# A vision-transformer layer on one core: second norms, router logits and weight conversions in another order

## The chip, the core and the metric

One NeuronCore of a Trainium2 chip runs the whole kernel in one launch. Its engines are TensorE (PE; PEld is its weight load), VectorE (DVE), ScalarE (ACT), GpSimd (POOL) and SyncE (SP, which here issues DMAs). The metric is the time of one execution on the device in microseconds (us), the median of several.

## The reference, cut to what matters

Eight images of 64x64 pixels become 256 tokens of 192 numbers each, plus one class token, 257 rows per image. Then:

```
h = h + ssm_convolution(layernorm(h))          # along the 257 positions, by Fourier transforms
x = layernorm(h)                               # the "second norm"
logits = x @ w_gate                            # 192 -> 8 experts
top 2 experts per row, softmax over the two
h = h + sum over the two: gate * (gelu(x @ w_fc[e]) @ w_proj[e])      # 192 -> 768 -> 192
```

The rows are sorted by expert in blocks of 128 rows (40 blocks), and each block runs through its expert's two matmuls.

## The kernel before

Each engine has one hand-written program; they meet in semaphores (`wait_ge`, `then_inc`), and each engine works strictly in the order written. The 2056 rows lie in 16 tiles of 128 positions (two halves `lt` of eight images `b`), plus one small tile for the last position of each image. The middle of the kernel works in four **pairs** `c` = 0 to 3 of images, four tiles each.

For a pair the order of the data is:

- PE `transform(c)`, DVE `products(c, f)` and PE `inverse(c)` (L1479, two halves of 8 matmuls each) give the convolution's output in two PSUM banks, `y_bank(c)`: 4 and 5 for pairs 0 to 2, 0 and 1 for pair 3.
- DVE `second_stats(c)` adds it to the residual `h` (L1094, semaphore `h2_ready`, two per pair), takes means and variances (L1098, L1102) and writes `veps` (L969). POOL `root(n)` makes the inverse root (L585). DVE `mean_times_root` (L1025) then signals `norm_ready`.
- ACT `second_norm(c)` writes the normed rows `xp` (four instructions, L795, `x_ready`) and their 16-bit high parts (L806, `xhigh_ready`). `xp` has room for two pairs, so pair `c` also waits for `xlow_ready` of pair `c - 2`: POOL's `x_low(k)` (L596, L597), the low parts.
- PE `turn_x(c)` (L1454, L1455) transposes the four tiles into PSUM banks 6 and 7. ACT `x_turned(c)` (L811, L812) copies them out. PE `logit_strips(c)` (L1463) multiplies by the router weights into bank 6, ACT `strips(c)` (L817) copies that, PE `logits_back(c)` (L1470) transposes it into bank 7, and DVE `pair_logits(c)` (L1109) copies the logits out (`lg_ready`).

All four pairs share banks 6 and 7, so `turn_x(c)` waits for `lg_ready` of the pair before it:

```
pe.wait_ge(x_ready, 4 * c + 4)
if c:
    pe.wait_ge(lg_ready, c)
    pe.wait_ge(strip_sb, c)
```

The last positions go their own way: PE `last_positions` (L1490), an ACT copy (L831), one matmul (L1513), then DVE `last_positions` (L1115 to L961). Their rows are transposed and multiplied last (PE L1521 to L1525, ACT L841, L842, DVE L1173).

When all logits are there, DVE picks the experts (from L1180), ranks and places the rows, and writes the index table `idx` (L1247). POOL's gathers (L609) fetch the rows of each block, and the expert loop starts: PE `turn_rows`, `up` (L1556), `turn_hidden`, `down`.

Between all of that the expert weights are turned into 16-bit high and low parts: 24 **pieces**, three per expert. ACT `high_parts` (L775) waits for the piece's load, DVE `low_parts` (L1053, `piece_low`) for the high part. Pieces 0 to 8 are made ahead of the loop, the others inside it at fixed blocks (`UNIT_SLOTS`: piece 15 at block 4). SP issues the loads of an expert's pieces when the buffer is free: expert 3's wait for `piece_low` 4, 5 and 6, expert 5's for 7, 8 and 9. In SP's order the stores of the base output `h` come behind expert 3's loads and the end of the last positions, then the store of the rows `x_rows` (which waits for the gates), then the loads of experts 4 to 7.

Of the kernel before, what the change touches and what calls it, by code (L numbers as in the profile page):

```python
# [31 lines left out]
ACT = mybir.ActivationFunctionType  # L32
AX = mybir.AxisListType

P = 128
# [143 lines left out]
def vit_layer(nc, t, out):  # L179

    with ExitStack() as ctx:
# [276 lines left out]
        def y_bank(c):  # L458
            return 4 if c < 3 else 0

        def root_tiles(a, n):

            if ROOTS[n] == "half":
                return a[:, 0:B]
            if ROOTS[n] == "last":
                return a[0:B, 2 * B:TILES]
            part, c = ROOTS[n]
            if part == "first":
                return a[:, B + 2 * c:B + 2 * c + 2]
            return a[:, 0:2 * B].rearrange("p (l b) -> p l b", l=2)[:, :, 2 * c:2 * c + 2]  # L470
# [166 lines left out]
        def _(act):  # L637
# [170 lines left out]
            def x_turned(c):  # L808

                act.wait_ge(xt_ps, c + 1)  # L810
                nc.scalar.activation(xt[:, 0, :], ps[:, 6, :], ACT.Copy)  # L811
                nc.scalar.activation(xt[0:D2, 1, :], ps[0:D2, 7, :], ACT.Copy).then_inc(xt_sb, 1)  # L812

            def strips(c):

                act.wait_ge(strip_ps, c + 1)
                nc.scalar.activation(lgt, ps[:, 6, 0:P], ACT.Copy).then_inc(strip_sb, 1)  # L817

# [4 lines left out]
            second_norm(0)  # L823
            x_turned(0)
            strips(0)
            second_norm(1)
            high_parts(3, 4, 5)
            x_turned(1)
            strips(1)
            act.wait_ge(parts_ps, 1)  # L830
            nc.scalar.activation(last_parts, ps[:, 2, 0:D], ACT.Copy).then_inc(parts_sb, 1)  # L831
            second_norm(2)
            x_turned(2)
            strips(2)
            high_parts(6, 7)
            second_norm(3)
            x_turned(3)
            strips(3)
            x_high(B // 2)
            act.wait_ge(xt_ps, B // 2 + 1)  # L840
# [22 lines left out]
        def _(dve):  # L863
# [242 lines left out]
            def pair_logits(c):  # L1106

                dve.wait_ge(logit_ps, c + 1)
                v.tensor_copy(lg[:, 0:2 * B].rearrange("p (l b) e -> p l b e", l=2)[:, :, 2 * c:2 * c + 2, :],  # L1109
                              ps[:, 7, 0:P].rearrange("p (l b e) -> p l b e", l=2, b=2)[..., 0:NE]).then_inc(lg_ready, 1)  # L1110

# [34 lines left out]
            mean_times_root(1, n1, norm_ready)  # L1146
            products(3, 1)
            pair_logits(0)
            low_parts(3)
            n2 = second_stats(2)  # L1150
            low_parts(4)
            mean_times_root(2, n2, norm_ready)
            low_parts(5)
            n3 = second_stats(3)
# [3 lines left out]
            pair_logits(2)  # L1158
            low_parts(6, 7)
            own.inc(v.memset(lg[:, 2 * B], 0.0))  # L1160
# [120 lines left out]

            low_parts(8)
            turned(0, 0)
# [15 lines left out]
        def _(pe):  # L1299
# [147 lines left out]
            def turn_x(c):  # L1447

                pe.wait_ge(x_ready, 4 * c + 4)
                if c:  # L1450
                    pe.wait_ge(lg_ready, c)
                    pe.wait_ge(strip_sb, c)
                for m in range(4):
                    nc.tensor.transpose(ps[:, 6, m * P:(m + 1) * P], xp[:, c % 2, m, 0:P], ident)  # L1454
                    ins = nc.tensor.transpose(ps[0:D2, 7, m * P:(m + 1) * P], xp[:, c % 2, m, P:D], ident)  # L1455
                ins.then_inc(xt_ps, 1)

            def logit_strips(c):

                pe.wait_ge(xt_sb, c + 1)  # L1460
                for k, (w, rows) in enumerate(((wga, P), (wgb, D2))):
                    for m in range(4):
                        ins = mm(ps[TA * m:TA * m + TA, 6, 0:P], lhsT=w[:, :], rhs=xt[0:rows, k, m * P:(m + 1) * P],  # L1463
                                 start=k == 0, stop=k == 1)
                ins.then_inc(strip_ps, 1)

            def logits_back(c):

                pe.wait_ge(strip_sb, c + 1)
                nc.tensor.transpose(ps[:, 7, 0:P], lgt, ident).then_inc(logit_ps, 1)  # L1470

            def inverse(c):

                pe.wait_ge(yhat_ready, 4 * c + 4)
                if 0 < c < 3:
                    pe.wait_ge(h2_ready, 2 * c)
                for lt in range(2):
                    for kt in range(KT):
                        ins = mm(ps[:, y_bank(c) + lt, 0:2 * D], lhsT=inv[:, kt, lt * P:(lt + 1) * P],  # L1479
                                 rhs=yhat[:, kt, 2 * c:2 * c + 2, :], start=kt == 0, stop=kt == KT - 1)  # L1480
                    ins.then_inc(y_ps, 1)
# [15 lines left out]
            pe.wait_ge(u00_ready, 1)  # L1497
            inverse(0)
            transform(2)
            inverse(1)  # L1500
            transform(3)
            turn_x(0)
            inverse(2)
            logit_strips(0)
            inverse(3)
            logits_back(0)
            turn_x(1)
            last_positions()
            logit_strips(1)
            logits_back(1)  # L1510
            turn_x(2)
            pe.wait_ge(parts_sb, 1)
# [145 lines left out]
```

## Time and profile before

| | us |
|---|---|
| median of 3 runs | 370.52 |
| lowest, highest of them | 369.17, 370.61 |
| the profiled execution's own time | 371.69 |
| its span | 369.9 |
| PE busy | 276.6 (75%) |
| DVE busy | 231.5 (63%) |
| POOL busy | 186.3 (50%) |
| ACT busy | 171.9 (46%) |
| chain that ended last, by engine | PE 62%, DVE 17%, ACT 9%, DMA 5%, issue 4%, POOL 1% |

Times in the text are microseconds from the start of the profiled span. "Idle before, releaser" is how long an engine sat still before an instruction and what ended that; "issue" means that the profile shows nothing that it waited for. The expert loop begins at about 187 us and runs to the end.

### The profile page before, as it was taken

The numbers are of one execution on the slowest core, as the hardware profiler recorded it, in microseconds if no ns is written. First come the engines' busy times: TensorE is split into PE (matmuls) and PEld (weight loads), VectorE is DVE, ScalarE is ACT, GpSimd is POOL, SyncE is SP. The second block draws the span as 40 slices with busy tenths as digits, with TensorE's granted clock in tenths as the row PEclk, the third lists the DMA queues.
The fourth block names the chain that finished last, engine by engine and source line by source line (L and its number), as shares of the span: only waits on it lengthen the run. The fifth ranks groups of instructions, "written<-read, shape, count | busy, mean of one in ns | idle before, by whom it ended". The sixth has DMA issues, their size and how long they took to land.

```text
span 369.9 us, 7094 instructions
## 1 busy us (share of the span) xinstructions
PE 276.6 (75%) x2334; PEld 207.4 (56%) x2334; DVE 231.5 (63%) x535; ACT 171.9 (46%) x269; POOL 186.3 (50%) x151
## 2 busy tenths in 40 slices
PE   0504965879999991521259888999999999999970
PEld 0403844757555551210236666887887887887850
DVE  4999965354899937559926988444544545445430
ACT  5957585325432173630007776444444444444420
POOL 3888888742001205300142666666666666666531
PEclk9975585999999997555558999999999999999996
DMA  5992370900414513507643831223233232241200
GB/s 138 314 306 71 86 272 7 345 15 12 138 29 122 149 40 111 171 1 240 174 121 89 233 57 27 43 40 58 39 47 56 33 50 49 33 59 23 25 8 0
DMA packets 22816, 35.46 MB, mean 96 GB/s; under 512 B 5351, under 2 KB 16093, under 8 KB 22783
## 3 DMA queue, kind: packets, MB, share of 16 engines
q1 hardware_dynamic: 13406, 26.77, 23.6%
q0 software_dynamic: 9088, 7.65, 13.3%
q10 hardware_dynamic: 288, 0.59, 0.5%
q8 instruction: 22, 0.36, 0.4%
q14 instruction: 12, 0.09, 0.1%
HBM read 29.40 MB, written 7.16 MB: 99 GB/s over the span
## 4 chain that ended last, share of the span: by engine, by line
PE 62%; DVE 17%; ACT 9%; DMA 5%; issue 4%; POOL 1%; POOLq 0%; DVEq 0%; SPq 0%
PE ps L1556 17%; PE ps L1571 10%; PE ps L1579 7%; PE ps L1479 6%; PE ps L1566 5%; PE ps L1439 4%; DVE wroom L1053 2%; DMA stage<-w_proj 2%; ACT wroom L656 2%; PE ps L1332 2%; PE ps L1548 2%; ACT wroom L667 2%; PE ps L1349 2%; PE ps L1317 2%; DVE sroom L1230 1%
## 5 line engine op out<-in xcount | busy, mean ns | idle before, releaser
L618 POOL DMA_INDIRECT out<-sroom,idx x40 | 63.4, 1586 | 57.8 <-DVE sroom L1271 37.0
L1556 PE MATMUL ps<-wroom,sroom 128*128 x400 | 74.3, 335 | 5.1 <-issue 3.1
L1278 DVE SCALAR_TENSOR_TENSOR sroom<-ps,wsc,sroom 128x768 f16<-128x768 f32 x40 | 40.7, 1018 | 42.1 <-ACT sroom L854 42.1
L609 POOL DMA_INDIRECT sroom<-x_rows,idx x40 | 46.0, 1151 | 35.5 <-DVE idx L1247 23.6
L854 ACT ACTIVATE sroom<-ps,wsc 128x768 f16<-128x768 f32 x40 | 36.0, 900 | 55.2 <-PE ps L1579 55.2
L851 ACT ACTIVATE sroom<-ps,wsc 128x768 f32<-128x768 f32 x40 | 35.9, 898 | 49.6 <-PE ps L1556 49.6
L1556 PEld LDWEIGHTS ps<-wroom,sroom 128*128 128x128 f16 x400 | 39.1, 100 | 30.0 <-issue 9.9
L578 POOL DMA_INDIRECT sroom<-px,id_sb x32 | 43.7, 1366 | 9.8 <-issue 9.8
L1571 PE MATMUL ps<-wroom,sroom 128*128 x480 | 46.5, 247 | 0.1
L585 POOL TENSOR_TENSOR rstd<-veps,mhalf 128x2 f32<-128x2 f32 (+3 forms) x11 | 10.4, 942 | 59.5 <-DVE veps L969 59.4
L1571 PEld LDWEIGHTS ps<-wroom,sroom 128*128 128x128 f16 x480 | 37.4, 98 | 3.1 <-issue 0.4
L1271 DVE TENSOR_SCALAR sroom<-ps,gate 128x192 f32<-128x192 f32 x40 | 16.7, 418 | 30.2 <-PE ps L1571 28.8
L1579 PE MATMUL ps<-cst,sroom 128*128 128x128 f32 x240 | 33.6, 277 | 1.4 <-ACT sroom L851 1.3
L1579 PEld LDWEIGHTS ps<-cst,sroom 128*128 128x128 f32 x240 | 26.8, 143 | 2.3 <-ACT sroom L851 2.3
L1566 PE MATMUL ps<-wroom,sroom 128*128 x240 | 26.6, 246 | 1.1 <-ACT sroom L854 1.1
L1439 PE MATMUL ps<-uroom,fwd_sb 128*128 128x384 f32 x64 | 21.5, 489 | 0.8 <-DVE sroom L1083 0.8
L1479 PE MATMUL ps<-sroom,inv_sb 128*128 128x384 f32 x64 | 21.4, 488 | 0.0
L1566 PEld LDWEIGHTS ps<-wroom,sroom 128*128 128x128 f16 x240 | 19.5, 98 | 1.7 <-issue 1.3
L1256 DVE COPY sroom<-ps 128x384 f16<-128x384 f16 x40 | 13.9, 349 | 6.9 <-PE ps L1548 6.9
L1439 PEld LDWEIGHTS ps<-uroom,fwd_sb 128*128 128x128 f32 x64 | 12.0, 190 | 9.7 <-DVE sroom L1083 1.4
L1548 PE MATMUL ps<-ident,sroom 128*128 128x128 f16 x120 | 13.6, 223 | 5.1 <-DMA sroom<-x_rows,idx 5.1
L1479 PEld LDWEIGHTS ps<-sroom,inv_sb 128*128 128x128 f32 x64 | 11.9, 190 | 8.2 <-issue 0.5
(272 smaller groups left out, 450.5 us busy)
## 6 DMA issues: line engine op xcount, KB each, us to landing
stage<-w_fc SPq DMA_DIRECT2D x5, 512.0 KB, 5.0
stage<-w_proj SPq DMA_DIRECT2D x5, 512.0 KB, 6.0
stage<-w_proj SPq DMA_DIRECT2D x4, 576.0 KB, 4.9
uroom<-w_fc SPq DMA_DIRECT2D x4, 512.0 KB, 8.0
uroom<-w_proj SPq DMA_DIRECT2D x4, 512.0 KB, 5.2
x_rows<-sroom SPq DMA_DIRECT2D x2, 800.0 KB
sroom<-w_fc SPq DMA_DIRECT2D x4, 384.0 KB, 3.2
sroom<-w_fc SPq DMA_DIRECT2D x8, 192.0 KB, 3.9
```

The lines of the kernel that those rows point to most:

```text
L578: nc.gpsimd.indirect_dma_start(raw0[:, half, g * B * 3:(g + 1) * B * 3], None, t["px0"], bass.IndirectOffsetOnAxis(ap=id0[:, half * GP + g ...
L609: nc.gpsimd.indirect_dma_start(xs[:, r, :], None, x_rows, bass.IndirectOffsetOnAxis(ap=idx[:, i:i + 1].bitcast(U32), axis=0), bounds_check ...
L618: nc.gpsimd.indirect_dma_start(out_rows, bass.IndirectOffsetOnAxis(ap=idx[:, i:i + 1].bitcast(U32), axis=0), o_sb[:, i % O_RING, :], None, ...
L851: nc.scalar.activation(hs[:, par].rearrange("p (k n) -> p k n", k=2), ps[:, 0:2, 0:H // 2], ACT.Gelu_apprx_tanh, scale=fc_back).then_inc(h ...
L854: nc.scalar.activation(hh[:, par].rearrange("p (k n) -> p k n", k=2), ps[:, 2:4, 0:H // 2], ACT.Copy, scale=h_scale).then_inc(hh_ready, 1)
L1278: v.scalar_tensor_tensor(out=hl[:, par].rearrange("p (k n) -> p k n", k=2), in0=ps[:, 2:4, 0:H // 2], scalar=h_scale, in1=hh[:, par].rearr ...
L1439: ins = mm(ps[:, 2 * f + k, 0:2 * D], lhsT=fwd[:, m, kt * P:(kt + 1) * P], rhs=u[:, m, 2 * c:2 * c + 2, :], start=m == 0, stop=m == 1)
L1479: ins = mm(ps[:, y_bank(c) + lt, 0:2 * D], lhsT=inv[:, kt, lt * P:(lt + 1) * P], rhs=yhat[:, kt, 2 * c:2 * c + 2, :], start=kt == 0, stop= ...
L1556: ins = mm(ps[:, half, 0:H // 2], lhsT=x3[:, par, x * P:(x + 1) * P], rhs=fc16[:, bass.ds(e * H + (w * N_FC + half * (H // 2)), H // 2)], ...
L1566: mm(ps[:, 5 + par, 0:D], lhsT=hh[:, par, k * P:(k + 1) * P], rhs=pj16[:, bass.ds(e * HT * D + (N_PJ + k * D), D)], start=k == 0, stop=False)
L1571: ins = mm(ps[:, 5 + par, 0:D], lhsT=hidden[:, par, k * P:(k + 1) * P], rhs=pj16[:, bass.ds(e * HT * D + k * D, D)], start=False, stop=k = ...
L1579: ins = nc.tensor.transpose(ps[:, 2 + k // 3, (k % 3) * P:(k % 3 + 1) * P], hs[:, par, k * P:(k + 1) * P], ident)
```

## The change

- Pairs 1 and 3 use PSUM banks 4 and 5 for their transposes, strips and logits instead of 6 and 7 (`x_bank`). `turn_x(1)` waits for pair 2's residual additions (`h2_ready` 6), `turn_x(2)` and `turn_x(3)` for the logit copy of the pair two before (`lg_ready` 1 and 2).
- PE: `inverse(3)` is cut in halves with `logits_back(0)` between them; `turn_x(2)` goes ahead of `logits_back(1)`.
- DVE: `second_stats(2)` goes ahead of `pair_logits(0)` and of all low parts; `low_parts(3, 4)` follow `mean_times_root(2)`, piece 5 follows `pair_logits(2)`, pieces 6 and 7 move from before the picks to just ahead of the expert loop.
- ACT: `second_norm(1)` ahead of `strips(0)`, `second_norm(2)` ahead of `x_turned(1)`, `high_parts(6, 7)` behind `strips(3)`.

```diff
+        def x_bank(c):
+            return 6 if c % 2 == 0 else 4
...
-                nc.scalar.activation(xt[:, 0, :], ps[:, 6, :], ACT.Copy)
-                nc.scalar.activation(xt[0:D2, 1, :], ps[0:D2, 7, :], ACT.Copy).then_inc(xt_sb, 1)
+                nc.scalar.activation(xt[:, 0, :], ps[:, x_bank(c), :], ACT.Copy)
+                nc.scalar.activation(xt[0:D2, 1, :], ps[0:D2, x_bank(c) + 1, :], ACT.Copy).then_inc(xt_sb, 1)
...
             x_turned(0)
+            second_norm(1)
             strips(0)
-            second_norm(1)
             high_parts(3, 4, 5)
+            second_norm(2)
             x_turned(1)
             strips(1)
             act.wait_ge(parts_ps, 1)
             nc.scalar.activation(last_parts, ps[:, 2, 0:D], ACT.Copy).then_inc(parts_sb, 1)
-            second_norm(2)
             x_turned(2)
             strips(2)
-            high_parts(6, 7)
             second_norm(3)
             x_turned(3)
             strips(3)
+            high_parts(6, 7)
             x_high(B // 2)
...
             products(3, 1)
+            n2 = second_stats(2)
             pair_logits(0)
-            low_parts(3)
-            n2 = second_stats(2)
-            low_parts(4)
             mean_times_root(2, n2, norm_ready)
-            low_parts(5)
+            low_parts(3, 4)
             n3 = second_stats(3)
             pair_logits(1)
             mean_times_root(3, n3, norm_ready)
             last_positions()
             pair_logits(2)
-            low_parts(6, 7)
+            low_parts(5)
...
-            low_parts(8)
+            low_parts(6, 7, 8)
             turned(0, 0)
...
                 pe.wait_ge(x_ready, 4 * c + 4)
-                if c:
-                    pe.wait_ge(lg_ready, c)
-                    pe.wait_ge(strip_sb, c)
+                if c == 1:
+                    pe.wait_ge(h2_ready, 6)
+                elif c:
+                    pe.wait_ge(lg_ready, c - 1)
...
-            inverse(3)
+            inverse(3, 0)
             logits_back(0)
+            inverse(3, 1)
             turn_x(1)
             last_positions()
             logit_strips(1)
+            turn_x(2)
             logits_back(1)
-            turn_x(2)
```

How the rows move, first on PE around the transposes of pair 2 (before; L1490 are the last positions, L1463 the strips of pair 1, L1470 the transpose back of pair 1, L1454 and L1455 the first transposes of pair 2):

```order
L1490 MATMUL ps<-sroom,cst 32x192 x16
L1463 MATMUL ps<-sroom,wga 32x128 [waits xt_sb]
L1463 MATMUL ps<-sroom,wga 32x128 x3
L1463 MATMUL ps<-sroom,wgb 32x128 x4
L1470 MATMUL ps<-cst,sroom 128x128 [waits strip_sb]
L1454 MATMUL ps<-cst,sroom 128x128 [waits strip_sb,lg_ready,x_ready]
L1455 MATMUL ps<-cst,sroom 64x128
```

and with the change (the same rows have lines L1492, L1465, L1456, L1457, L1472):

```order
L1492 MATMUL ps<-sroom,cst 32x192 x16
L1465 MATMUL ps<-sroom,wga 32x128 [waits xt_sb]
L1465 MATMUL ps<-sroom,wga 32x128 x3
L1465 MATMUL ps<-sroom,wgb 32x128 x4
L1456 MATMUL ps<-cst,sroom 128x128 [waits lg_ready,x_ready]
L1457 MATMUL ps<-cst,sroom 64x128
```

The transposes of pair 2 now stand ahead of the transpose back of pair 1, and wait neither for `strip_sb` nor for pair 1's logit copy.

On ACT from the strips of pair 1 to the norm of pair 3, before (L817 strips, L831 the copy of the last positions, L795 the norms, L806 the high parts of x, L811 and L812 the copies of the transposes, L775 weight pieces 6 and 7):

```order
L817 ACTIVATE sroom<-ps 128x128 [waits strip_ps]
L831 ACTIVATE stage<-ps 128x192 [waits parts_ps]
L795 ACTIVATE sroom<-hroom,nmr,rstd 128x192 [waits xlow_ready,norm_ready]
L795 ACTIVATE sroom<-hroom,nmr,rstd 128x192 x3
L806 ACTIVATE sroom<-sroom 128x2x2x192 [waits x_ready]
L811 ACTIVATE sroom<-ps 128x512 [waits xt_ps]
L812 ACTIVATE sroom<-ps 64x512
L817 ACTIVATE sroom<-ps 128x128 [waits strip_ps]
L775 ACTIVATE wroom<-uroom,wsc 128x768 [waits units_in3]
L775 ACTIVATE wroom<-uroom,wsc 128x768 [waits units_in4]
L795 ACTIVATE sroom<-hroom,nmr,rstd 128x192 [waits xlow_ready,norm_ready]
```

and with the change (L820, L835, L814, L815, L798):

```order
L820 ACTIVATE sroom<-ps 128x128 [waits strip_ps]
L835 ACTIVATE stage<-ps 128x192 [waits parts_ps]
L814 ACTIVATE sroom<-ps 128x512 [waits xt_ps]
L815 ACTIVATE sroom<-ps 64x512
L820 ACTIVATE sroom<-ps 128x128 [waits strip_ps]
L798 ACTIVATE sroom<-hroom,nmr,rstd 128x192 [waits xlow_ready,norm_ready]
L798 ACTIVATE sroom<-hroom,nmr,rstd 128x192 x3
```

The norm of pair 2 stands further ahead, and nothing is left between the strips of pair 2 and the norm of pair 3.

On DVE behind the last products, before (L1109 is the logit copy of pair 0, L1053 pieces 3 and 4, L1094 the additions of pair 2, L1098 and L1102 its statistics, L1025 the product for its norm):

```order
L1109 COPY lg<-ps 128x2x16 [waits logit_ps]
L1053 SCALAR_TENSOR_TENSOR wroom<-sroom,wsc,wroom 128x768 [waits piece_high]
L1094 TENSOR_TENSOR hroom<-hroom,ps 128x384 [waits y_ps] x2
L1098 BN_STATS stats<-hroom 128x6 [waits h2_ready]
L1098 BN_STATS stats<-hroom 128x6 x3
L1102 BN_AGGR mv<-stats 128x2 [waits vec_own]
L1102 BN_AGGR mv<-stats 128x2 x3
L969 TENSOR_SCALAR veps<-mv 128x2x2 [waits vec_own]
L1053 SCALAR_TENSOR_TENSOR wroom<-sroom,wsc,wroom 128x768 [waits piece_high]
L1025 SCALAR_TENSOR_TENSOR nmr<-mv,rstd 128x2x2 [waits rstd_ready]
```

and with the change (L1112, L1056, L1097, L1101, L1105, L1028):

```order
L1097 TENSOR_TENSOR hroom<-hroom,ps 128x384 [waits y_ps] x2
L1101 BN_STATS stats<-hroom 128x6 [waits h2_ready]
L1101 BN_STATS stats<-hroom 128x6 x3
L1105 BN_AGGR mv<-stats 128x2 [waits vec_own]
L1105 BN_AGGR mv<-stats 128x2 x3
L972 TENSOR_SCALAR veps<-mv 128x2x2 [waits vec_own]
L1112 COPY lg<-ps 128x2x16 [waits logit_ps]
L1028 SCALAR_TENSOR_TENSOR nmr<-mv,rstd 128x2x2 [waits rstd_ready]
L1056 SCALAR_TENSOR_TENSOR wroom<-sroom,wsc,wroom 128x768 [waits piece_high] x2
```

The additions and statistics of pair 2 no longer stand behind the logit copy of pair 0.

## Rows read from the trace of the kernel before

**Rows 1.** Chain of waits that ended last, 128 to 165 us (start us, us, what)
```profile
143.22 3.31 issue
```
**Rows 2.** Timeline of PE (start us, us, engine, line, op, out<-in, count [idle before <-releaser])
```profile
129.46 5.43 PE L1479 MATMUL ps<-sroom,inv_sb 128*128 128x384 f32 x16
...
135.33 0.30 PE L1454 MATMUL ps<-cst,sroom 128*128 128x128 f32 x1 [0.33 <-issue]
...
137.65 0.40 PE L1463 MATMUL ps<-sroom,wga 128*32 128x128 f32 x8
...
146.54 0.45 PE L1454 MATMUL ps<-cst,sroom 128*128 128x128 f32 x1 [7.41 <-issue]
...
154.67 0.48 PE L1454 MATMUL ps<-cst,sroom 128*128 128x128 f32 x1 [2.92 <-ACT sroom L795]
...
157.80 0.65 PE L1463 MATMUL ps<-sroom,wga 128*32 128x128 f32 x8 [1.16 <-ACT sroom L812]
...
188.85 3.38 PE L1556 MATMUL ps<-wroom,sroom 128*128 x10 [1.48 <-issue]
```
**Rows 3.** Timeline of DVE, 135 to 186 us
```profile
135.03 0.19 DVE L1109 COPY lg<-ps 128x32 f32<-128x32 f32 x1 [6.21 <-PE ps L1470]
...
136.07 1.01 DVE L1094 TENSOR_TENSOR hroom<-hroom,ps 128x384 f32<-128x384 f32 x2
...
138.70 0.17 DVE L969 TENSOR_SCALAR veps<-mv 128x4 f32<-128x4 f32 x1
...
141.24 2.38 DVE L1053 SCALAR_TENSOR_TENSOR wroom<-stage,wsc,wroom 128x1152 f16<-128x1152 f32 x1
...
146.25 0.18 DVE L1109 COPY lg<-ps 128x32 f32<-128x32 f32 x1
...
147.47 0.62 DVE L1025 SCALAR_TENSOR_TENSOR nmr<-mv,rstd 128x4 f32<-128x4 f32 x1 [1.04 <-POOL rstd L585]
...
152.18 1.93 DVE L1053 SCALAR_TENSOR_TENSOR wroom<-uroom,wsc,wroom 128x768 f16<-128x768 f32 x2
...
155.57 0.06 DVE L1169 MEMSET ohb<- 128x4 uint32 x1
...
161.60 0.30 DVE L1180 TENSOR_REDUCE rs<-lg 128x17 f32<-128x136 f32 x1
...
184.23 1.41 DVE L1053 SCALAR_TENSOR_TENSOR wroom<-uroom,wsc,wroom 128x1152 f16<-128x1152 f32 x1
```
**Rows 4.** Timeline of ACT, 136 to 211 us
```profile
136.43 0.60 ACT L811 ACTIVATE sroom<-ps 128x512 f32<-128x512 f32 x1 [1.14 <-PE ps L1455]
...
138.47 0.28 ACT L817 ACTIVATE sroom<-ps 128x128 f32<-128x128 f32 x1 [0.97 <-PE ps L1463]
...
152.77 1.85 ACT L795 ACTIVATE sroom<-hroom,nmr,rstd 128x192 f32<-128x192 f32 x4
...
156.68 0.60 ACT L811 ACTIVATE sroom<-ps 128x512 f32<-128x512 f32 x1 [1.18 <-PE ps L1455]
...
159.10 0.28 ACT L817 ACTIVATE sroom<-ps 128x128 f32<-128x128 f32 x1 [1.35 <-PE ps L1463]
...
160.62 0.18 ACT L841 ACTIVATE sroom<-ps 128x8 f32<-128x8 f32 x1 [1.00 <-PE ps L1522]
...
210.26 1.75 ACT L775 ACTIVATE wroom<-uroom,wsc 128x768 f16<-128x768 f32 x2
```
**Rows 5.** Timeline of POOL, 141 to 185 us
```profile
141.26 1.14 POOL L597 TENSOR_TENSOR sroom<-sroom 128x512 f16<-128x512 f32 x1
...
146.42 1.01 POOL L585 TENSOR_TENSOR rstd<-veps,mhalf 128x4 f32<-128x4 f32 x1 [4.02 <-DVE veps L969]
...
184.00 1.10 POOL L609 DMA_INDIRECT sroom<-x_rows,idx  x1 [23.62 <-DVE idx L1247]
```
**Rows 6.** Busy time by stretch: start:end, length, PE PEld DVE ACT POOL, PEclk, DMA share, GB/s
```profile
142.00:143.00 1.00, 0.00 (x0) 0.00 (x0) 1.00 (x1) 1.00 (x3) 0.41 (x1) 0.73 0.62 178
```
**Rows 7.** DMA issues, 85 to 225 us (line, count, KB each, median us to landing)
```profile
uroom<-w_fc SPq DMA_DIRECT2D x4, 192.0 KB, 6.3
```

More of the change, by code:

```diff
@@ L810, in x_turned @@
                 act.wait_ge(xt_ps, c + 1)
-                nc.scalar.activation(xt[:, 0, :], ps[:, 6, :], ACT.Copy)
-                nc.scalar.activation(xt[0:D2, 1, :], ps[0:D2, 7, :], ACT.Copy).then_inc(xt_sb, 1)
+                nc.scalar.activation(xt[:, 0, :], ps[:, x_bank(c), :], ACT.Copy)
+                nc.scalar.activation(xt[0:D2, 1, :], ps[0:D2, x_bank(c) + 1, :], ACT.Copy).then_inc(xt_sb, 1)
             def strips(c):
                 act.wait_ge(strip_ps, c + 1)
-                nc.scalar.activation(lgt, ps[:, 6, 0:P], ACT.Copy).then_inc(strip_sb, 1)
+                nc.scalar.activation(lgt, ps[:, x_bank(c), 0:P], ACT.Copy).then_inc(strip_sb, 1)
             for c in range(1, B // 2):
@@ L1109, in pair_logits @@
                 v.tensor_copy(lg[:, 0:2 * B].rearrange("p (l b) e -> p l b e", l=2)[:, :, 2 * c:2 * c + 2, :],
-                              ps[:, 7, 0:P].rearrange("p (l b e) -> p l b e", l=2, b=2)[..., 0:NE]).then_inc(lg_ready, 1)
+                              ps[:, x_bank(c) + 1, 0:P].rearrange("p (l b e) -> p l b e", l=2, b=2)[..., 0:NE]).then_inc(lg_ready, 1)
             def last_positions():
@@ L1449, in turn_x @@
                 pe.wait_ge(x_ready, 4 * c + 4)
-                if c:
-                    pe.wait_ge(lg_ready, c)
-                    pe.wait_ge(strip_sb, c)
+                if c == 1:
+                    pe.wait_ge(h2_ready, 6)
+                elif c:
+                    pe.wait_ge(lg_ready, c - 1)
                 for m in range(4):
-                    nc.tensor.transpose(ps[:, 6, m * P:(m + 1) * P], xp[:, c % 2, m, 0:P], ident)
-                    ins = nc.tensor.transpose(ps[0:D2, 7, m * P:(m + 1) * P], xp[:, c % 2, m, P:D], ident)
+                    nc.tensor.transpose(ps[:, x_bank(c), m * P:(m + 1) * P], xp[:, c % 2, m, 0:P], ident)
+                    ins = nc.tensor.transpose(ps[0:D2, x_bank(c) + 1, m * P:(m + 1) * P], xp[:, c % 2, m, P:D], ident)
                 ins.then_inc(xt_ps, 1)
@@ L1462, in logit_strips @@
                     for m in range(4):
-                        ins = mm(ps[TA * m:TA * m + TA, 6, 0:P], lhsT=w[:, :], rhs=xt[0:rows, k, m * P:(m + 1) * P],
+                        ins = mm(ps[TA * m:TA * m + TA, x_bank(c), 0:P], lhsT=w[:, :], rhs=xt[0:rows, k, m * P:(m + 1) * P],
                                  start=k == 0, stop=k == 1)
@@ L1469, in logits_back, with inverse @@
                 pe.wait_ge(strip_sb, c + 1)
-                nc.tensor.transpose(ps[:, 7, 0:P], lgt, ident).then_inc(logit_ps, 1)
-            def inverse(c):
+                nc.tensor.transpose(ps[:, x_bank(c) + 1, 0:P], lgt, ident).then_inc(logit_ps, 1)
+            def inverse(c, *halves):
                 pe.wait_ge(yhat_ready, 4 * c + 4)
@@ L1476, in inverse @@
                     pe.wait_ge(h2_ready, 2 * c)
-                for lt in range(2):
+                for lt in halves:
                     for kt in range(KT):
@@ L1497, in _ @@
             pe.wait_ge(u00_ready, 1)
-            inverse(0)
+            inverse(0, 0, 1)
             transform(2)
-            inverse(1)
+            inverse(1, 0, 1)
             transform(3)
             turn_x(0)
-            inverse(2)
+            inverse(2, 0, 1)
             logit_strips(0)
-            inverse(3)
+            inverse(3, 0)
             logits_back(0)
+            inverse(3, 1)
             turn_x(1)
```

## The prediction

> **What bounds the kernel now.** I read the page first: PE holds 62% of the chain that ended last, nearly all of it the expert loop. The change touches nothing in a block of that loop, so a gain can only come from the loop starting sooner. So I followed the chain through the stretch ahead of the loop, and then the timelines of the engines there. The chain has a piece in which PE waits for nothing that the profile shows, 3.31 us from 143.22 [rows 1]. PE's timeline has the whole hole: 7.41 us idle before the transposes of pair 2 at 146.54, though their data (ACT's norm of pair 2) was there at 143.22 [rows 1, 2]. DVE's timeline names the releaser: `lg_ready` of pair 1 is the logit copy at 146.25, done 0.18 later, just before PE moves [rows 3]. PE had made those logits by about 139; the copy stood behind DVE's work on pair 3. So the wait that ended last there is a logit copy standing in line, on a bank that pair 2 needs. Before that, DVE itself sat idle for 6.21 us until 135.03, waiting for pair 0's logits [rows 3], with pair 2's residual additions right behind in its order (136.07), although PE had pair 2's sums ready before 129.46, when it began `inverse(3)` [rows 2]. And ACT put pieces 6 and 7 (1.75 for two of that form [rows 4]) ahead of the norm of pair 3, which began at 152.77 [rows 4]. All three are what the change moves.
>
> The end of this stretch is the start of the picks, 161.60 [rows 3]. From there to PE's first block at 188.85 [rows 2] DVE works through a chain that the change leaves alone.
>
> **The norm of pair 2.** DVE is free at 135.03 - 6.21 = 128.82. Now the additions come first. From the first addition to `veps` takes 138.70 - 136.07 = 2.63 [rows 3], so `veps` at 131.4. POOL's root takes 1.01 and starts some 0.2 after `veps` (146.42, against the logit copy at 146.25 that follows `veps` on DVE) [rows 3, 5]; then DVE's product, 0.62 where POOL's low parts of x run at the same time [rows 3]. I keep the 0.62, as `x_low(1)` again follows the root. The norm of pair 2 can start at 133.3 instead of 141.3 (143.22 less its own 1.9). ACT is free by then: it begins pieces 3 to 5 about 129.8, behind pair 0's strips, which PE ended at 129.46, and needs 3.0 for them (1.75 for two, and half as much again for the third, which is longer by half). It is done with norm and high parts 2.7 later, at 136.0.
>
> **PE and ACT up to pair 2's strips.** `inverse(3)` from 129.46 takes 5.26 with its overlap, plus 0.2 for the transpose back between its halves: pair 1's transposes start at 134.95. From there the row's own distances at PE's full clock: ACT copies 1.10 later (136.43 - 135.33), the strips of pair 1 2.32 later (137.65 - 135.33), so at 137.27; ACT's strip copy 0.82 after that [rows 2, 4]. Pair 2's transposes follow the strips directly at 138.05 with no wait left: their data is from 135.2, their logit copy (pair 0's) from 132.5. ACT copies them at 139.15, PE's strips follow 1.12 later (157.80 - 156.68, pair 3's two copies) at 140.27, ACT's strip copy 0.82 after that, and 0.17 later the norm of pair 3 starts, at **141.26 instead of 152.77: 11.51 sooner**.
>
> **Does DVE deliver pair 3's norm by then?** After pair 2's product it makes low parts of pieces 3 and 4, 0.94 each, one of them held up by POOL as the 1152-wide one was: 2.38 where the same form takes 1.41 alone, POOL's L597 running from 141.26 [rows 3, 5]. That is 133.3 + 1.88 + 0.97 = 136.1; `veps` of pair 3 at 138.8, root and product until 140.7. ACT wants it at 141.26: 0.56 spare. This is what is late next if anything is.
>
> **The clock.** PE stopped working at 139.1, and in the stretch 142 to 143 the mean granted clock was 0.73 [rows 6]: in it the clock fell from 2.4 to 1.2 GHz, some 3.5 after PE's last work. At the lower level the transposes to ACT's copy take 156.68 - 154.67 = 2.01 against 1.10 [rows 2, 4]. With the change PE works until 141.4 and needs only wait until 143.16 (the norm's first row to PE, 154.67 - 152.77 = 1.90). That is a pause of 1.8, half of the pause that took the clock before. I take the full clock for pair 3's transposes: **0.91 more**; for the strips behind them the low one, as before. The other end is no gain here.
>
> **What is added on the path.** Pieces 6 and 7 on ACT now stand between pair 3's strips and the last rows' copies: 1.75, of which ACT idled 1.00 before L841 [rows 4], and with small gaps 1.06 is cover: **0.69 given back**. On DVE, pair 3's logit copy must not come before the work ahead of it is done. After the last positions and pair 2's logits (144.3) stand piece 5 (1.41, or 2.38 if POOL holds it) and the clearing and casts, which took 155.63 - 152.18 - 1.88 = 1.57 [rows 3]: done at 148.3 at worst. The logits of pair 3 come at 147.5, the copies of the last rows on ACT at 148.9 either way. So it is hidden, by 0.1; if that cover goes, it costs what DVE is late by.
>
> **What is moved behind the picks.** DVE has low parts 6 and 7 (1.88) before the first block, with piece 8. In before's clock piece 8 began at 184.23 and took 1.41 [rows 3]; all three end at 187.5. PE had the first block's rows transposed at 187.37 (188.85 less its idle 1.48) and DVE's copy of them can't be sooner; that idle time is "issue", PE's own (it reads the block's registers there), and not the copy's [rows 2]. So DVE is 0.1 late for a copy that has about a microsecond to spare. Bounds: 0, or the full 1.88. I take 0, by the row at 188.85.
>
> **SP's queue.** Expert 3's third load waits for piece 5's low part, now about 146.7 (143.6 before), and the base output's stores stand behind it, now before the picks as then. The rows' store waits for the gates, which come after the picks' start at about 149.9. Nothing on the path waits for either sooner: 0. Expert 5's loads now wait for piece 6; see the last rival. The new banks cost nothing: `turn_x(1)` waits for the additions of pair 2, done at 129.8, 5 us before PE is there.
>
> **The sum.** 11.51 + 0.91 - 0.69 = 11.7 us. Picks at 149.9. Against the profiled execution's own 371.69 that is 360.0. The runs' median is 1.17 lower than that execution, so the forecast for a median is 370.52 - 11.7 = **358.8 us**, 3.2% faster. A measurement of this kernel can tell about 0.5% (1.9 us) from no change.
>
> **The rivals.**
> - **The clock is down at pair 3** (chance 0.24). For it: PE has many short pauses between 138 and 143. Against it: it worked more in the 4 us ahead than before. The gain is 10.8, so 359.7.
> - **DVE and POOL are late for pair 3** (0.07). Both low parts and the additions could be held by POOL, another 2 us; less the spare 0.56 that is 1.4: 360.2. The row at 141.24 speaks for it, but POOL has only one such pair of instructions to run in that time.
> - **The first gathers are held up** (0.03). Three low parts now run from 184.23 to 187.5 in before's time, across the first gathers. With one of them in the way the first gather took 1.10 [rows 5]. If it had to wait for all three and then take its 1.10, it would end at 188.6 instead of 185.1, 3.5 later, a gain of 8.2: 362.3. What speaks against it is that it starts at 184.00, ahead of the first low part, and that the next gathers have 4 us to spare. The Trainium skill ("SBUF — State Buffer", Who interferes with whom) has a DVE instruction with two SBUF inputs block a GpSimd instruction that reads SBUF, fully and for its whole length, and puts descriptor writing outside that case. By the first half this rival would be so, by the second not; the 1.10 goes with the second.
> - **The hole is only closed by what the chain calls issue** (0.02). If another wait stood right behind the logit copy, only the 3.31 would be gained: 367.2. Against it: I find each input of pair 2 over 2 us early.
> - **Slower, by weights that come late** (0.05, of which 0.03 no change and 0.02 slower). Expert 5's loads were issued early; now they wait for the low parts of 6, 7 and 8, from 185.2 to 187.5 in before's time. They land in 6.3 [rows 7], by 194, and ACT needs the first of them at 210.26 [rows 4]. It decides only if they come 16 us later than that, and the kernel would be slower than before if they came 16 + 11.7 = 28 us later. Nothing in the trace loads that slowly.
>
> **How the numbers follow.** The forecast itself has 0.59. The first two rivals lie within a microsecond and a half of it, so the range reaches from 357.4 (the clock full to the end, 0.48 more on the strips, and 0.9 of spread between runs) to 361.6 (the DVE case with that spread, and most of the way to the gathers). All cases but the last are faster by over 0.5%: 0.95; within 0.5% 0.03; slower 0.02.
>
> **What would show it.** Right: PE's idle time before pair 2's transposes under 0.5 instead of 7.41; the norm of pair 3 at 141.3; 1.1 between pair 3's transposes and ACT's copy; picks at 149.9; PE's first block 27.2 after the picks, as before. Wrong: PE waiting for `x_ready` of pair 2, a norm of pair 3 that starts when DVE's product ends instead of after pair 2's strips, a longer time from picks to first block, or ACT waiting for a load at block 4.

## The result, and the profile after

The changed kernel took **357.44 us** (median of 4, 356.59 to 360.04) against 370.44 us; the ratio is 0.9668, 95% interval 0.9614 to 0.9722. Two more sets of runs of the same kernel gave 0.9674 (0.9648 to 0.9700) and 0.9678 (0.9643 to 0.9712), so it is about 12.1 us faster. One execution of the last set was disturbed (600.58 us) and is left out of its figures here and below. The forecast was 358.8 us, from a gain of 11.7, with a range from 357.4: the 357.44 lies at the very edge of it, the medians of the two further sets (358.44 and 358.71) near the forecast.

The page of the changed kernel: its span, the busy line, the chain by engine.

```profile
span 355.7 us, 7094 instructions
...
PE 272.1 (76%) x2334; PEld 205.9 (58%) x2334; DVE 232.5 (65%) x535; ACT 171.8 (48%) x269; POOL 188.2 (53%) x151
...
PE 64%; DVE 17%; ACT 9%; DMA 5%; issue 3%; POOL 0%; POOLq 0%; DVEq 0%; SPq 0%
```

PE's timeline, the rows that answer to [rows 2] (L1456 was L1454, L1465 was L1463, L1559 was L1556):

```profile
121.10 0.27 PE L1456 MATMUL ps<-cst,sroom 128*128 128x128 f32 x1
...
133.31 0.27 PE L1456 MATMUL ps<-cst,sroom 128*128 128x128 f32 x1
...
136.29 0.33 PE L1456 MATMUL ps<-cst,sroom 128*128 128x128 f32 x1
...
138.54 0.43 PE L1465 MATMUL ps<-sroom,wga 128*32 128x128 f32 x8 [0.63 <-ACT sroom L815]
...
139.72 0.33 PE L1472 MATMUL ps<-cst,sroom 128*128 128x128 f32 x1 [0.40 <-ACT sroom L820]
...
141.46 0.48 PE L1456 MATMUL ps<-cst,sroom 128*128 128x128 f32 x1 [1.42 <-ACT sroom L798]
...
144.59 0.65 PE L1465 MATMUL ps<-sroom,wga 128*32 128x128 f32 x8 [1.16 <-ACT sroom L815]
...
176.13 3.08 PE L1559 MATMUL ps<-wroom,sroom 128*128 x10 [1.33 <-DVE sroom L1257]
```

The hole of 7.41 us before pair 2's transposes is gone: they start at 136.29 with no idle time. Between them and pair 3's are pauses of 0.63, 0.40 and 1.42, all ended by ACT, the last by its norm.

DVE's timeline, answering to [rows 3] (L1097 was L1094, L1112 was L1109, L1028 was L1025, L1056 was L1053, L1181 was L1180):

```profile
127.21 1.00 DVE L1097 TENSOR_TENSOR hroom<-hroom,ps 128x384 f32<-128x384 f32 x2
...
131.69 2.92 DVE L1056 SCALAR_TENSOR_TENSOR wroom<-sroom,wsc,wroom 128x768 f16<-128x768 f32 x2
...
137.53 0.19 DVE L1112 COPY lg<-ps 128x32 f32<-128x32 f32 x1 [0.20 <-PE ps L1472]
...
138.45 0.63 DVE L1028 SCALAR_TENSOR_TENSOR nmr<-mv,rstd 128x4 f32<-128x4 f32 x1 [0.73 <-POOL rstd L588]
...
145.90 0.06 DVE L1170 MEMSET ohb<- 128x4 uint32 x1
...
146.74 0.19 DVE L1112 COPY lg<-ps 128x32 f32<-128x32 f32 x1 [0.77 <-PE ps L1472]
...
148.93 0.30 DVE L1181 TENSOR_REDUCE rs<-lg 128x17 f32<-128x136 f32 x1
...
171.55 3.27 DVE L1056 SCALAR_TENSOR_TENSOR wroom<-uroom,wsc,wroom 128x768 f16<-128x768 f32 x3
```

The additions of pair 2 start at 127.21, in the instant in which the products end. The idle 6.21 before pair 0's logit copy is now 0.91 (130.93). Of pair 2 only the product for its norm stands behind that copy, and it had to wait for POOL's root anyway (130.09 and 1.01 long, so until 131.10). Pieces 3 and 4 took 2.92 where two such take 1.93 alone. The casts end at 145.96 and DVE then waits 0.77 for pair 3's logits, so they were hidden.

ACT's timeline, answering to [rows 4] (L798 was L795, L814 was L811, L820 was L817, L778 was L775, L844 was L841):

```profile
131.80 1.86 ACT L798 ACTIVATE sroom<-hroom,nmr,rstd 128x192 f32<-128x192 f32 x4 [0.66 <-DVE nmr L1028]
...
139.38 0.28 ACT L820 ACTIVATE sroom<-ps 128x128 f32<-128x128 f32 x1 [0.90 <-PE ps L1465]
...
139.56 1.85 ACT L798 ACTIVATE sroom<-hroom,nmr,rstd 128x192 f32<-128x192 f32 x4
...
143.47 0.60 ACT L814 ACTIVATE sroom<-ps 128x512 f32<-128x512 f32 x1 [1.19 <-PE ps L1457]
...
146.07 1.75 ACT L778 ACTIVATE wroom<-uroom,wsc 128x768 f16<-128x768 f32 x2
...
147.97 0.15 ACT L844 ACTIVATE sroom<-ps 128x8 f32<-128x8 f32 x1
...
196.31 1.75 ACT L778 ACTIVATE wroom<-uroom,wsc 128x768 f16<-128x768 f32 x2
```

The norm of pair 3 follows pair 2's strip copy. Behind pair 3's strips stand the two pieces, and then L844 with no idle time before it: it now waits for ACT, not for PE. Piece 15 at block 4 (196.31) follows the work before it with no idle time: ACT waits for no load there.

POOL's timeline, answering to [rows 5]:

```profile
139.01 1.15 POOL L600 TENSOR_TENSOR sroom<-sroom 128x512 f16<-128x512 f32 x1
...
142.36 3.27 POOL L599 TENSOR_TENSOR sroom<-sroom 128x256 f16<-128x256 f32 x1 [0.22 <-ACT sroom L809]
...
171.31 1.10 POOL L612 DMA_INDIRECT sroom<-x_rows,idx  x1 [22.49 <-DVE idx L1248]
...
172.71 1.65 POOL L612 DMA_INDIRECT sroom<-x_rows,idx  x1 [0.30 <-issue]
```

The busy time by stretch, answering to [rows 6] (the columns are those given there; the clock is the column behind POOL):

```profile
140.00:141.00 1.00, 0.04 (x1) 0.00 (x0) 0.93 (x3) 1.00 (x4) 0.17 (x1) 1.00 0.00 0
141.00:142.00 1.00, 0.54 (x3) 0.51 (x4) 0.45 (x3) 0.97 (x2) 0.41 (x1) 0.62 0.00 0
142.00:143.00 1.00, 1.00 (x6) 0.91 (x5) 0.83 (x3) 0.28 (x1) 0.78 (x2) 0.50 0.00 0
```

At 141.46, where the transposes of pair 3 start, the clock is already down.

Set out by stretches that both kernels have, from the start rows of the kernel before and of the three profiles of the changed kernel (the second and third are those of after_again and after_third below). The first row before is this one:

```profile
122.62 0.27 PE L1454 MATMUL ps<-cst,sroom 128*128 128x128 f32 x1
```

| stretch | before | changed, three profiles |
|---|---|---|
| start to pair 0's transposes | 122.62 | 121.10, 122.05, 120.35 |
| to pair 3's norm | 30.15 | 18.46, 18.46, 18.46 |
| to the picks | 8.83 | 9.37, 9.01, 9.37 |
| to the first block's first matmul | 27.25 | 27.20, 27.25, 27.29 |
| to the fourth block's | 16.47 | 15.24, 15.56, 17.00 |
| to the end | 164.58 | 164.33, 164.27, 164.43 |

The second and third stretches hold the change: 38.98 before, 27.83, 27.47 and 27.83 after, a gain of 11.2 to 11.5. The first and the fifth differ between executions of the same program, and in the three profiles they added 2.8, 1.5 and 1.7 more. The span of a single profile (14.2 us less) is therefore more than the change is worth.

### The profile page after: what moved, and what is told of

It is laid out like the page before. It is cut to its first block, busy times and chain, and to the rows that moved or that the text cites. A ratio compares the mean times of both kernels' runs of the same rounds, so it can differ in the third digit from the quotient of the medians.

```text
span 355.7 us, 7094 instructions
## 1 busy us (share of the span) xinstructions
PE 272.1 (76%) x2334; PEld 205.9 (58%) x2334; DVE 232.5 (65%) x535; ACT 171.8 (48%) x269; POOL 188.2 (53%) x151
## 4 chain that ended last, share of the span: by engine, by line
PE 64%; DVE 17%; ACT 9%; DMA 5%; issue 3%; POOL 0%; POOLq 0%; DVEq 0%; SPq 0%
PE ps L1559 18%; PE ps L1574 10%; PE ps L1582 7%; PE ps L1481 6%; PE ps L1569 5%; PE ps L1440 4%; ACT wroom L659 2%; DMA stage<-w_proj 2%; DVE wroom L1056 2%; PE ps L1333 2%; PE ps L1551 2%; ACT wroom L670 2%; PE ps L1350 2%; PE ps L1318 1%; DVE sroom L1231 1%
## 5 line engine op out<-in xcount | busy, mean ns | idle before, releaser
L1559 PE MATMUL ps<-wroom,sroom 128*128 x400 | 72.9, 330 | 5.8 <-DVE sroom L1257 3.4
L1559 PEld LDWEIGHTS ps<-wroom,sroom 128*128 128x128 f16 x400 | 38.5, 99 | 29.9 <-issue 9.3
```

What stands on the lines that cost most here:

```text
L1559: ins = mm(ps[:, half, 0:H // 2], lhsT=x3[:, par, x * P:(x + 1) * P], rhs=fc16[:, bass.ds(e * H + (w * N_FC + half * (H // 2)), H // 2)], ...
```

## The experiments

Each was timed beside the kernel before; ratios are to that. "Picks" are counted from pair 0's transposes, 38.98 before and 27.83 in the changed kernel, so that the start's variation drops out.

### The banks alone

```diff
 # the kernel before
+        def x_bank(c):
+            return 6 if c % 2 == 0 else 4
...
-                if c:
-                    pe.wait_ge(lg_ready, c)
-                    pe.wait_ge(strip_sb, c)
+                if c == 1:
+                    pe.wait_ge(h2_ready, 6)
+                elif c:
+                    pe.wait_ge(lg_ready, c - 1)
```

> The kernel before with the two bank pairs and the new waits of turn_x alone; every engine's order is the old one. Theory (the order of DVE, ACT and PE carries most, the banks only free pair 2's transposes from the logit copy): PE starts pair 2's transposes when its norm is done, 143.3 instead of 146.5 in before's clock, and nothing else moves, so 3.3 us sooner, ratio 0.991. Rival (the banks carry the gain, the orders only use it): 9 us or more, ratio 0.976 or below.

Measured: 367.3 us, ratio 0.9901 (0.9876 to 0.9927), picks at 35.73. PE in its trace:

```profile
136.79 0.30 PE L1458 MATMUL ps<-cst,sroom 128*128 128x128 f32 x1 [2.23 <-DVE hroom L1097]
...
142.83 0.47 PE L1458 MATMUL ps<-cst,sroom 128*128 128x128 f32 x1 [2.25 <-ACT sroom L798]
```

Pair 2's transposes (142.83) start 0.05 behind the norm (140.92 and 1.86 long), and the gain is 3.3 in the trace, 3.6 in the times. The rival of a gain that is all the banks' falls. That nothing else moves was not so: pair 1's transposes (136.79) now wait for pair 2's additions on DVE and start 1.9 later than before, counted from pair 0's. It cost nothing, as ACT was still 0.49 early for pair 2's norm (2.39 before). In the new order the additions are done at 128.2, 5 us before those transposes.

### The order alone

```diff
 # the changed kernel
-            return 6 if c % 2 == 0 else 4
+            return 6
...
-                if c == 1:
-                    pe.wait_ge(h2_ready, 6)
-                elif c:
-                    pe.wait_ge(lg_ready, c - 1)
+                if c:
+                    pe.wait_ge(lg_ready, c)
+                    pe.wait_ge(strip_sb, c)
...
             logit_strips(1)
-            turn_x(2)
             logits_back(1)
+            turn_x(2)
```

> The changed kernel with all pairs on banks 6 and 7 again and the old waits; turn_x(2) has to go behind logits_back(1) with that. Theory: pair 2's transposes wait for pair 1's logit copy, which DVE makes 1.4 us after the point at which they start in the changed kernel, and nothing more is lost: ratio 0.971 (10.8 us faster than before). Rival (the banks carry it): the hole of 7 us before pair 2's transposes is back, ratio 0.985 or above.

Measured: 359.66 us, ratio 0.9703 (0.9677 to 0.9729). The norm of pair 3 stood 19.66 behind pair 0's transposes, 1.2 later than in the changed kernel (1.4 expected), but the picks at 28.20, only 0.4 later. PE's rows tell why:

```profile
142.48 0.30 PE L1455 MATMUL ps<-cst,sroom 128*128 128x128 f32 x1 [1.50 <-ACT sroom L798]
```

Pair 3's transposes ran at the full clock here (0.30 for the first, 0.48 in the changed kernel). So the order carries most: with the order in place the banks add 1.2 us at the norm of pair 3, of which the clock left 0.4 at the picks in these two profiles, and alone they are worth 3.3. In the times the two kernels' intervals overlap.

### Pair 2's statistics put back

```diff
 # the changed kernel
-            n2 = second_stats(2)
             pair_logits(0)
+            low_parts(3)
+            n2 = second_stats(2)
+            low_parts(4)
             mean_times_root(2, n2, norm_ready)
-            low_parts(3, 4)
```

> The changed kernel with one part undone on DVE: the second statistics of pair 2 again behind pair 0's logit copy and piece 3. Theory: they start at 132.0 instead of 127.2 of the changed kernel's clock, ACT's norm of pair 2 stands ahead of pair 1's copies, so all that follows is 4.8 us later: ratio 0.980. Rival (pair 2 has slack and the transposes of pair 1 set the time): under 1.5 us lost, ratio 0.971 or below.

Measured: 365.75 us, ratio 0.9867 (0.9835 to 0.9899). The rival falls; of the theory the direction holds and the size doesn't: the picks are at 34.59, so 6.8 lost, not 4.8. PE, POOL and ACT in its trace:

```profile
140.67 0.65 PE L1466 MATMUL ps<-sroom,wga 128*32 128x128 f32 x8 [5.21 <-ACT sroom L815]
...
141.84 0.47 PE L1457 MATMUL ps<-cst,sroom 128*128 128x128 f32 x1
```

```profile
134.52 1.71 POOL L588 TENSOR_TENSOR rstd<-veps,mhalf 128x4 f32<-128x4 f32 x1 [11.30 <-DVE veps L972]
```

```profile
136.92 1.86 ACT L798 ACTIVATE sroom<-hroom,nmr,rstd 128x192 f32<-128x192 f32 x4 [6.10 <-DVE nmr L1028]
...
145.99 1.85 ACT L798 ACTIVATE sroom<-hroom,nmr,rstd 128x192 f32<-128x192 f32 x4
```

I had left out two things. POOL's root took 1.71 instead of 1.01, with DVE's piece 4 running beside it; with that the norm of pair 2 is 5.4 late. And PE, idle for 5.21 before pair 1's strips, came back at the low clock (0.65 for what takes 0.40), and stayed there through pair 2's transposes, 1.3 more by pair 3's norm, which is 6.75 late. So here a delay of 5.4 cost 6.8, by the clock.

### Pieces 6 and 7 put back, on ACT and on both

```diff
 # the changed kernel; the lines of DVE only in the second kernel
+            high_parts(6, 7)
             second_norm(3)
             x_turned(3)
             strips(3)
-            high_parts(6, 7)
...
-            low_parts(5)
+            low_parts(5, 6, 7)
...
-            low_parts(6, 7, 8)
+            low_parts(8)
```

> The changed kernel with ACT's high parts of pieces 6 and 7 again ahead of pair 3's norm (1.75 us). Theory: the norm of pair 3 is 1.75 later and the last rows' copies get 0.69 back, so 1.1 us lost: ratio 0.970. Rival (DVE or POOL set pair 3's norm, not ACT): under 0.6 us lost; the idle time before the norm's first instruction would then be ended by DVE.

Measured: 360.47 us, ratio 0.9723 (0.9696 to 0.9750); the norm of pair 3 1.65 later than in the changed kernel, the picks at 28.93, 1.10 later, as worked out.

> The changed kernel with pieces 6 and 7 as before on both engines: ACT's high parts ahead of pair 3's norm, DVE's low parts behind piece 5 and ahead of the picks. Theory (DVE had 0.8 us to spare before pair 3's logit copy, and two low parts are 1.9): pair 3's copy is 0 to 1.2 us later than with the high parts alone put back, ratio 0.974 against the 0.972 measured there. Rival (they had cost the start of the expert loop as much as they freed here): no difference to that, 0.972 or below.

Measured: 360.53 us, ratio 0.9735 (0.9717 to 0.9752), picks at 28.95. DVE in its trace:

```profile
143.73 1.93 DVE L1056 SCALAR_TENSOR_TENSOR wroom<-uroom,wsc,wroom 128x768 f16<-128x768 f32 x2
...
147.59 0.06 DVE L1170 MEMSET ohb<- 128x4 uint32 x1
...
148.22 0.19 DVE L1112 COPY lg<-ps 128x32 f32<-128x32 f32 x1 [0.57 <-PE ps L1472]
```

The two low parts (1.93, not held up by POOL here) end in time: DVE's work ahead of the copy is done at 147.65, and pair 3's logits come at 148.22. So to have DVE's low parts ahead of the picks cost nothing in this order, and no more do they ahead of the loop: what moving the pieces gave against this kernel is on ACT alone. Whether DVE's move could be left out of the changed kernel no run shows: there DVE has only 0.77 to spare before pair 3's logit copy, and the two low parts take 1.93. There is no difference in the trace to the high parts alone, as the rival had it, but the start of the loop was the same 27.1 behind the picks, so not for its reason: DVE simply had the room. The theory's 0 to 1.2 came out at its lower end.

### Pieces 6 and 7 still later on ACT

```diff
 # the changed kernel
-            high_parts(6, 7)
             x_high(B // 2)
...
-            high_parts(8)
+            high_parts(6, 7, 8)
```

> The changed kernel with ACT's high parts of pieces 6 and 7 behind the copies of the last rows, next to piece 8. Theory (they hold the last rows' copies up): those copies start 0.5 us sooner, as soon as PE has the transposes, so a ratio 0.0015 lower than the changed kernel's in this call. Rival (DVE is late there instead): no difference.

Measured: 357.82 us, ratio 0.9655 (0.9624 to 0.9687), where the changed kernel timed beside it had 0.9674 (0.9648 to 0.9700). The intervals overlap. In the trace, from the norm of pair 3 to the picks, it is 8.83 against 9.37: 0.54 sooner. That is the size of the term that I had put at 0.69.

### The clock kept up ahead of the picks

```diff
 # the changed kernel
+            def fill(n, bank):
+                for _ in range(n):
+                    mm(ps[:, bank, 0:P], lhsT=ident16[:, :], rhs=ident16[:, :], start=True, stop=True)
...
+            fill(8, 2)
             logit_strips(2)
+            fill(4, 2)
             logits_back(2)
+            fill(24, 2)
             turn_x(3)
+            fill(18, 2)
             logit_strips(3)
```

> The changed kernel with 54 matmuls added on PE whose result nobody reads, in its pauses ahead of the strips of pair 2, the transposes of pair 3 and the strips of pair 3. Theory (PE's pauses take the clock from 2.4 to 1.2 GHz at 141, and that costs what the forecast had put at 0.91, and the strips 0.48): the clock stays at 2.4 GHz until the strips of pair 3 are done, the picks are 1.3 us sooner, ratio 0.0035 lower than the changed kernel's. Rival (the clock falls whatever PE does there): the filling matmuls run at the low level, twice as long, and the kernel is 1 to 2 us slower.

Measured: 356.94 us, ratio 0.9637 (0.9608 to 0.9667). PE and DVE in its trace:

```profile
140.18 1.50 PE L1499 MATMUL ps<-ident 128*128 128x128 f16 x24
...
141.76 0.33 PE L1456 MATMUL ps<-cst,sroom 128*128 128x128 f32 x1
...
144.01 0.43 PE L1465 MATMUL ps<-sroom,wga 128*32 128x128 f32 x8 [0.16 <-ACT sroom L815]
```

```profile
146.18 0.17 DVE L1112 COPY lg<-ps 128x32 f32<-128x32 f32 x1
```

The clock stayed up to 149, and from the norm of pair 3 to the picks it is 8.03, 1.34 less than 9.37. So the low clock there comes with PE's pauses, and costs about what the forecast had reckoned with (0.91 and 0.48). The times have 1.5 us less than the changed kernel timed beside it (358.44), with intervals that overlap. Now DVE's casts end last before pair 3's copy (146.18, no idle time, though PE had the logits at 145.5).

> A version to beat both: the changed kernel with the 54 filling matmuls, the high parts of pieces 6 and 7 behind the last rows' copies, and five small casts and clears of DVE moved behind pair 3's logit copy. Theory (with the clock kept, DVE's casts and ACT's pieces are what ends last before the picks): 0.9 us less than the filled kernel, 2.4 us less than the changed one, ratio 0.961. Rival (the last rows' own chain of transposes and copies ends last already): as the filled kernel, 0.9637.

Measured: 357.02 us, ratio 0.9628 (0.9605 to 0.9650), and 7.28 from pair 3's norm to the picks, 0.75 less again and 2.1 less than in the changed kernel. By the traces this is the shortest; by the times it is 0.4 to 0.5% below the changed kernel, which was not timed beside it, and the intervals still overlap (0.9648 to 0.9700 there), so as a time it is not shown.

### The clock in the loop

In the first profile of the changed kernel the clock rose 2.7 us after the loop's first matmul (at 178.8; the expectations below have it as 2.5), in the kernel before 8.2 (197.1). Two runs tried to fill PE's pause ahead of the loop, two were the changed kernel again.

```diff
 # the changed kernel: 40 in the first kernel; 70, and 20 more, in the second
             ins.then_inc(slot_ps, 1)
+            fill(40, 1)
...
             turn_rows(0)
+            fill(20, 1)
             units_of_expert(0)
```

> The changed kernel with 40 matmuls added on PE whose result nobody reads, between the slot matmuls and the first block's transposes, where PE waits 5.3 us for the gather. Theory (the loop starts at 1.2 GHz because PE did little before, and the first two blocks pay for it): the clock rises at or before the first block, whose ten matmuls take 1.8 instead of 3.1 to 3.4, and the kernel gains 1.3 to 2.7 us, ratio 0.004 to 0.007 lower. Rival (the blocks then wait for gathers, pieces or copies instead): under 0.5 us.

Measured: 358.29 us, ratio 0.9665 (0.9638 to 0.9692), no gain. The clock rose in the filling and had fallen again when the loop began:

```profile
171.00:174.00 3.00, 1.24 (x20) 0.92 (x17) 3.00 (x4) 0.00 (x0) 2.44 (x2) 1.00 0.46 112
174.00:175.00 1.00, 0.00 (x0) 0.00 (x0) 0.71 (x4) 0.00 (x0) 0.94 (x1) 0.65 0.82 245
175.00:184.00 9.00, 7.80 (x28) 4.11 (x29) 2.25 (x5) 3.45 (x4) 2.07 (x3) 0.50 0.51 146
```

> The changed kernel with 70 filling matmuls before the first block's row transposes and 20 behind them. In the kernel with 40 the clock rose at 170.7 inside them and fell at 174.2, just before the loop. Theory (the loop's first two blocks at the low level cost 1.3 to 2.7 us, and PE's pause of 1.7 us let the clock fall): it stays up into the loop, the first ten matmuls take 1.8, ratio 0.963. Rival (the clock falls there whatever PE does, or the filling holds the transposes up): the first ten take 3.4 as before, and the ratio is that of the changed kernel or above, 0.967 to 0.972.

Measured: 357.86 us, ratio 0.9646 (0.9621 to 0.9670). PE in its trace:

```profile
169.61 5.38 PE L1499 MATMUL ps<-ident 128*128 128x128 f16 x70
...
175.16 1.28 PE L1499 MATMUL ps<-ident 128*128 128x128 f16 x20
...
177.10 1.80 PE L1565 MATMUL ps<-wroom,sroom 128*128 x10 [0.66 <-issue]
...
182.16 3.00 PE L1565 MATMUL ps<-wroom,sroom 128*128 x10 [0.62 <-issue]
```

The first block's ten matmuls took 1.80, and in the second block the clock was down again (3.00). The fourth block came 16.16 behind the first, against 16.5 to 17.1 in the other variants, and the first was 0.2 later behind the picks. Neither forecast is right: the clock was carried into the loop and fell again 5.5 us into it (182.6); what made it fall no run shows.

> The changed kernel unaltered. In its first profile the clock rose 2.5 us after the loop's first matmul, in the kernel before and in the four variants so far 8.2 to 8.9 us after it. Theory (the change does not reach the loop's clock, the early rise was that execution's): the rise comes again at 8 to 9 us in this profile, the span is near 357, the ratio 0.967 to 0.970. Rival (the change brings the early rise with it): 2.5 us again, and a span of 355.7.

Measured: 358.44 us, ratio 0.9674, a rise at 180.4, 3.6 behind the first matmul (176.77; the next expectation has it as 3.4). That spoke for the rival, the span of 356.6 for the theory.

> The changed kernel once more, unaltered. In its two profiles the loop's clock rose 2.5 and 3.4 us after the first matmul, in the kernel before and in all variants 8 to 9 us after it, though the variants run the same from the picks on. Theory (it is chance, as the stretch from the picks to the loop is the same in all): 8 to 9 us in this profile, and the fourth block starts 16.5 us after the first. Rival (something in this kernel makes it early): 2.5 to 3.5 us again, and 15.2 to 15.6. The ratio in either case 0.966 to 0.969.

Measured: 358.71 us, ratio 0.9678, and a rise at 184.5, 9.0 behind the first matmul. The same kernel does both, so the early rise is not the change's. Its rows of the first two blocks:

```profile
175.47 3.38 PE L1559 MATMUL ps<-wroom,sroom 128*128 x10 [1.48 <-issue]
...
181.41 3.29 PE L1559 MATMUL ps<-wroom,sroom 128*128 x10
```

## Why the prediction was right, and where a step missed

- **The logit copy in line.** Right. Taking only the bank wait away gains the 3.3 us that the chain called issue; putting pair 2's statistics back behind the copy costs 6.8.
- **The norm of pair 2** at 133.3: the trace has 131.80, in a profile that reached pair 0's transposes 1.52 sooner (122.62 less 121.10), so 133.32.
- **The norm of pair 3**, 11.51 sooner: measured 11.69, in each of three profiles. The 0.18 more came from the path on PE: `inverse(3)` with the transpose back in it took 5.37 instead of 5.49, and pair 1's strips 0.69 instead of 0.78. The room that I gave DVE, 0.56, is 0.48 (its product ends at 139.08, ACT starts at 139.56).
- **The clock, 0.91**, is the step that failed. I reasoned that a pause of 1.8 us after PE's last work is half of the one that took the clock before. The pause was even shorter, 1.42, and pair 3's transposes ran at the low clock: from them to ACT's copy it took 2.01 (141.46 to 143.47), where 1.1 was to show me right. In the first and third profile of the changed kernel the clock was down when pair 3's transposes began, in the first from 141.2, 1.2 us behind PE's last matmul, in the third from 140.1, 0.8 behind it; in the second (after_again) they began at the full clock, which fell at 142.8 in their midst, and the stretch to the picks was 0.36 shorter. The length of the last pause does not decide it: it was 1.42 in all three, and in order_only, with 1.50, the clock stayed up through the transposes. That run also shows that the size was right, had the clock held: 1.10 to ACT's copy. The run that filled PE's pauses, the short ones before pair 2's strips too, kept the clock; those I had named under the rival, and gave it 0.24. The rival with the low clock (10.8) is nearer to the 11.15 measured than the forecast is. The row of after_again, with the same pause ahead and 0.33 where the first profile has 0.48:

```profile
142.41 0.33 PE L1456 MATMUL ps<-cst,sroom 128*128 128x128 f32 x1 [1.42 <-ACT sroom L798]
```

- **Pieces 6 and 7 on ACT, 0.69 given back**: 0.54 by the run that moved them further.
- **DVE's casts, hidden by 0.1**: hidden by 0.77. I had let POOL hold up piece 5 (2.38), and it took 1.40 here.
- **Low parts ahead of the loop, 0**: right, 27.20 to 27.29 from the picks to the first block in three profiles, 27.25 before. The first gather took 1.10 as before. What the Trainium skill ("SBUF — State Buffer", Who interferes with whom) infers of descriptor writing fits that: it needs the write interface that DVE and GpSimd share, and a DVE instruction with both inputs in SBUF takes only the read one. The second gather took 1.65 instead of 1.11, as in every run with three low parts there and in none with piece 8 alone (1.12 in banks_only and pieces67_back), so for the second the measurement does not bear that inference out. Nobody waited for the second; the rival is out.
- **Expert 5's loads**: ACT waits for none.
- **The sum** was 11.7; the stretch gave 11.2 to 11.5. In before's time the picks came at 150.45 (148.93 and 1.52), not at 149.9. The times show about 12.1. Where the other 0.6 to 0.9 comes from is not shown; the start of the kernel and the clock in the loop each vary by more than that between executions.

So the mechanism held, and that the number came out near is in part luck. In the stretch of the first profile the clock's 0.91 was not there, 0.18 more came with the norm and 0.15 with the pieces: 11.15. The 0.9 that the times have beyond that, and that no step accounts for, brought the gain back near the forecast.

What stays open: no run takes out the cut of `inverse(3)`, or ACT's norm of pair 2 ahead of pair 1's copies, by itself, so their shares are not known. Nor is it shown what decides when the clock falls and rises. The runs show that work filled in ahead of pair 3 keeps it up, and that the same program can have it rise 2.7 or 9.0 us into the loop.

## What to carry to other kernels

Where the profile says "issue" behind a long idle time, look at what the instruction waits for in the code and find the engine that signals it: here it was a copy of 0.2 us standing behind 5 us of unrelated work, and with pair 2 on other banks PE no longer waited for it, which was worth 3.3 us. On an engine that works in order, small hand-overs go first and weight conversions into the time in which the engine would wait anyway. A second pair of banks pays only for what the order leaves over: 3.3 us alone, 0.4 to 1.2 on top of the order. And a clock that is forecast to hold is a term of its own with a chance of its own: it was 0.91 here, and of three executions the clock held in one, and there only for the first of the transposes.

## What the hardware showed unasked

- PE's granted clock fell 3.3 us behind PE's last matmul in the kernel before (142.5), and 1.2 and 0.8 behind it in two profiles of the changed one, after pauses of 0.63 and 0.40, within the one of 1.42.
- In the same program, three executions, the clock rose 2.7, 3.6 and 9.0 us after the loop's first matmul; the fourth block came 15.24, 15.56 and 17.00 behind the first.
- POOL's L599, 0.67 alone, took 3.27 from 142.36 in the changed kernel, while DVE ran its piece 5 (1.40) and the clearing and casts behind it, and DVE's L1119, 0.35 alone, took 1.01 beside POOL's L600: either engine can be the one held up.
